# Cross-attention scores from 64-row products in both array halves, and the context turned head by head

**Trace summary.** How to read it: one execution, slowest core, us unless ns; L and a number is a source line. 1 busy time by engine, 2 the same in 40 slices (tenths; PEclk the granted TensorE clock), 3 DMA queues, 4 the chain that set the end, 5 groups by cost and what they waited for, 6 DMA issues and landing times. The chain is left out here.

```text
span 1092.2 us, 18723 instructions
## 1 busy us (share of the span) xinstructions
PE 834.0 (76%) x5795; PEld 752.7 (69%) x5796; DVE 709.0 (65%) x1591; ACT 451.4 (41%) x838; POOL 477.6 (44%) x729
## 2 busy tenths in 40 slices
PE   1799999999999527999999999999950000008994
PEld 0698998998999416999999999999940000007984
DVE  3477887887887515777777777777637880006773
ACT  3545645645644105555555455565311100004442
POOL 5323323323321226355555455554122207774775
PEclk9799999999999759999999999999955555558997
DMA  2800000000000273000011000000002001113331
GB/s 68 196 11 11 10 19 10 10 19 10 10 0 1 58 107 77 21 20 20 21 29 29 19 19 19 19 10 1 1 6 87 1 0 50 55 55 86 103 103 44
DMA packets 48674, 39.10 MB, mean 36 GB/s; under 512 B 7779, under 2 KB 41957, under 8 KB 48369
## 3 DMA queue, kind: packets, MB, share of 16 engines
q1 hardware_dynamic: 44048, 29.44, 11.6%
q0 software_dynamic: 4576, 9.06, 2.6%
HBM read 20.69 MB, written 13.78 MB: 32 GB/s over the span
## 5 line engine op out<-in xcount | busy, mean ns | idle before, releaser
L341 POOL TENSOR_SCALAR kexp<-self_kt,gmask,bkg 64x512 f32<-64x512 f32 x64 | 48.8, 789 | 188.6 <-ACT self_kt L594 188.6
L416 PE MATMUL self_sc<-kexp,qexp 128*128 128x256 f32 x512 | 128.6, 396 | 0.9 <-issue 0.9
L416 PE MATMUL cross_sc<-kexp,qexp 128*128 128x256 f32 x512 | 123.1, 384 | 1.1 <-issue 1.1
L455 PE MATMUL cross_po<-vb,cross_pts 128*128 128x36 f32 x1024 | 121.8, 277 | 2.0 <-DVE cross_c L733 2.0
L455 PE MATMUL self_po<-vb,self_pts 128*128 128x36 f32 x1024 | 122.0, 277 | 1.6 <-DVE ctx L733 1.6
L455 PEld LDWEIGHTS self_po<-vb,self_pts 128*128 128x128 f32 x1024 | 121.5, 195 | 1.9 <-DVE ctx L733 1.9
L455 PEld LDWEIGHTS cross_po<-vb,cross_pts 128*128 128x128 f32 x1024 | 121.0, 194 | 2.3 <-DVE cross_c L733 2.3
L639 ACT ACTIVATE cross_pts<-cross_pt 128x512 f32<-128x512 f32 x128 | 68.9, 589 | 106.2 <-PE cross_pt L428 106.2
L709 DVE TENSOR_REDUCE cross_mx<-cross_sc 128x16 f32<-128x1024 f32 x64 | 78.4, 1225 | 52.7 <-PE cross_sc L416 51.8
L416 PEld LDWEIGHTS self_sc<-kexp,qexp 128*128 128x128 f32 x512 | 96.0, 195 | 18.9 <-issue 8.4
L416 PEld LDWEIGHTS cross_sc<-kexp,qexp 128*128 128x128 f32 x512 | 94.8, 193 | 18.6 <-issue 8.5
(11 more groups left out here) (193 smaller groups left out, 1708.6 us busy)
## 6 DMA issues: line engine op xcount, KB each, us to landing
sorted_rows<-pad SPq DMA_DIRECT2D x1, 4686.0 KB, 22.1
row<-sorted_rows SPq DMA_DIRECT2D x71, 66.0 KB, 1.9
self_xin<-x_tiles_dram SPq DMA_DIRECT2D x16, 256.0 KB, 2.8
cross_xin<-x_rows_dram SPq DMA_DIRECT2D x16, 256.0 KB, 2.6
cross_ct<-ctx_turned_dram SPq DMA_DIRECT2D x16, 256.0 KB, 2.6
ctxt<-ctx SPq DMA_DIRECT2D x56, 64.0 KB, 3.3
w<-w_dram SPq DMA_DIRECT2D x2, 1024.0 KB, 6.6
out_dram<-orow,row POOLq DMA_INDIRECT x71, 2.3
```

The source lines that it names most:

```text
L341: nc.gpsimd.tensor_scalar(m.kexp[64:128, fu, :, 1, g, :], kt[64:128, :].rearrange("p (b k) -> p b k", b=UB), m.gmask[64:128, g:g + 1], m.b ...
L416: last = nc.tensor.matmul(sc[c % 2][:, jj, :, b, :], m.qexp[:, u, 2 * c + b, 2 * jj:2 * jj + 2, :], m.kexp[:, u, 2 * c + b, jj, :, :], sta ...
L455: last = nc.tensor.matmul(po[:, 2 * OW * 2 * h:2 * OW * 2 * (h + 1)], pts[:, c % 2, jj, g, :], m.vb[:, u, c, h, :, :, :], start=True, stop ...
```

**Timings so far.**

| | before |
|---|---|
| median of 3 runs | 1091.1 us (1091.03 to 1091.27) |
| the profiled execution | 1094.42 us, its span 1092.2 us |
| PE busy | 834.0 us (76%) |
| PEld busy | 752.7 us (69%) |
| DVE busy | 709.0 us (65%) |
| ACT busy | 451.4 us (41%) |
| POOL busy | 477.6 us (44%) |
| cross score products | 123.1 us in 512 instructions of 128x256 |
| transfers that turn the context, on SP | 56, of 64 KB, 3.3 us to landing |

**Task.**

```python
x = x + _L0_attn_ref(_layernorm(x, axis=-1), ...)
x = x + _L0_xattn_ref(_layernorm(x, axis=-1), ctx_1024, ctx_1024, mask_1x1xSxS2_ik0, ...)
x = x + _L0_ffn_ref(_layernorm(x, axis=-1), ...)

def _L0_xattn_ref(query, key, value, mask, wq, bq, wk, bk, wv, bv, wo, bo):
    q = query @ wq.T + bq
    k = key @ wk.T + bk
    v = value @ wv.T + bv
    ...
    scores = jnp.einsum('bhqd,bhkd->bhqk', q, k) / math.sqrt(D_HEAD)
    scores = jnp.where(mask == 0, jnp.float32(-1000000000.0), scores)
    attn = jax.nn.softmax(scores, axis=-1)
    out = jnp.einsum('bhqk,bhkd->bhqd', attn, v)
    out = out.transpose(0, 2, 1, 3).reshape(b, s, D_MODEL)
    return out @ wo.T + bo
```

**Modification.** In the cross stage the constant rows are gone. `qx` and `kx` are dense in the partitions: rows 0 to 63 hold the classes of `jj` = 0, rows 64 to 127 those of `jj` = 1, and each score product contracts over 64 rows. The mask comes first, as one bfloat16 product of 512 columns per `jj` over 64 rows that starts the accumulation. Spreading the keys takes 4 operations on 128 partitions (2 on ScalarE, 2 on GpSimd) and not 8 on 64. The context of one head is turned by 4 transfers of 16 rows each; the first 3 heads after head 0 are issued before the load for unit 2, the others between it and the load for unit 3. Keys and values of unit 0 are projected ahead of the loop.

```diff
--- before.py
+++ after.py
@@ -33,6 +33,7 @@
 ROUNDS = BITS // 2
 SHARE = CAP // 4
 PAIRS = B // 2
+POOL_GROUPS = (1, 2)
 RING = 12
 EPS = 1e-5
 MASKED = -1e30
@@ -225,9 +226,12 @@
             ct = s.sb(pre + "ct", [P, 2, UT * P])
             yctx = s.sb(pre + "yctx", [P, UT, B])
             x2 = s.sb(pre + "x2", [P, UT, D])
-            ctx_moved = [sem(f"ctx_moved{j}") for j in range(2)]
-            laid = sem("laid")
-            ctx_moved_by_pool = sem("ctx_moved_by_pool")
+            first_by_act = sem("first_by_act")
+            head_moved = [sem(f"head{i}_moved") for i in range(4)]
+            even_moved, odd_moved = sem("even_moved"), sem("odd_moved")
+            laid, q_cleared = sem("laid"), sem("q_cleared")
+            dupb = s.sb(pre + "dupb", [P, 2 * T], BF16)
+            maskb = s.sb(pre + "maskb", [P, 2 * G * T], BF16)
             stats2 = s.sb(pre + "stats2", [P, UT, 6])
             moments2 = s.sb(pre + "moments2", [P, UT, 2])
             rstd2, veps2, negmean2 = (s.sb(pre + n, [P, UT]) for n in ("rstd2", "veps2", "negmean2"))
@@ -238,6 +242,8 @@
                 sem(n) for n in ("xn2_turned", "xn2_copied", "logits_ready", "logits_read", "kept", "x2_kept"))
             c2 = s.sb(pre + "c2", [P, UB, H // 2, HD])
             c2t = s.sb(pre + "c2t", [P, UT, UB // 2, 2, T // UT])
+        by_pool = len(POOL_GROUPS) if cross else G
+        by_act = G - len(POOL_GROUPS) if cross else G
         wq, wk, wv = (m.wqkv[:, n_att, w, :] for w in range(3))
         block = stack.enter_context(nc.Block())
 
@@ -245,12 +251,11 @@
 
             return po[:, 0:2 * OB].rearrange("p (h b j w) -> p b h j w", b=2, h=H // 2, j=2)
 
-        def turn_context(eng, j, q, moved):
-
-
-            rows = 64 * j + 16 * q
-            for d in range(HD):
-                eng.dma_start(m.ctxt[d:P:HD, H // 2 * j:H // 2 * (j + 1), q, :], m.ctx[rows:rows + 16, :, d, :]).then_inc(moved, 16)
+        def turn_context(eng, i, quarters, moved):
+
+            for q in quarters:
+                rows = 64 * (i // (H // 2)) + 16 * q
+                eng.dma_start(m.ctxt[:, i, q, :], m.ctx[rows:rows + 16, i % (H // 2), :, :]).then_inc(moved, 16)
 
         def keys_in(fu):
 
@@ -301,13 +306,17 @@
 
             load(0, 0)
             if cross:
-                for q in range(UT - 1):
-                    turn_context(sp, 0, q, ctx_moved[0])
+                turn_context(sp, 0, (0, 1), head_moved[0])
             load(1, 1)
             if cross:
-                for q in range(UT):
-                    turn_context(sp, 1, q, ctx_moved[1])
+                for i in range(1, 4):
+                    turn_context(sp, i, range(UT), head_moved[i])
             load(2, 0)
+            if cross:
+                for i in range(4, H // 2):
+                    turn_context(sp, i, range(UT), even_moved)
+                for i in range(H // 2, H):
+                    turn_context(sp, i, range(UT), odd_moved)
             load(3, 1)
             if not cross:
 
@@ -337,6 +346,12 @@
             def spread_k(f, fu):
 
                 wait_apart(pool, k_copied, f + 1)
+                if cross:
+                    for g in POOL_GROUPS:
+                        nc.gpsimd.tensor_scalar(m.kx[:, fu, :, g, :], kt[:, :].rearrange("p (b k) -> p b k", b=UB),
+                                                m.gmask[:, g:g + 1], m.bkg[:, n_att, g:g + 1], ALU.mult, ALU.add)\
+                            .then_inc(k_ready_by_pool, 1)
+                    return
                 for g in range(G):
                     nc.gpsimd.tensor_scalar(m.kexp[64:128, fu, :, 1, g, :], kt[64:128, :].rearrange("p (b k) -> p b k", b=UB),
                                             m.gmask[64:128, g:g + 1], m.bkg[64:128, n_att, g:g + 1], ALU.mult, ALU.add)\
@@ -346,11 +361,14 @@
             def move_ctx(i):
 
                 if known(i) and i == 0:
-                    turn_context(pool, 0, UT - 1, ctx_moved_by_pool)
-                    pool.wait_ge(ctx_moved_by_pool, 16 * HD)
-                    pool.wait_ge(ctx_moved[0], 16 * HD * (UT - 1))
-                if known(i) and i == 2:
-                    pool.wait_ge(ctx_moved[1], 16 * HD * UT)
+                    pool.wait_ge(head_moved[0], 16 * 2)
+                    pool.wait_ge(first_by_act, 16 * 2)
+                if known(i) and 0 < i < 4:
+                    pool.wait_ge(head_moved[i], 16 * UT)
+                if known(i) and i == 4:
+                    pool.wait_ge(even_moved, 16 * UT * (H // 2 - 4))
+                if known(i) and i == 5:
+                    pool.wait_ge(odd_moved, 16 * UT * (H // 2))
                 wait_apart(pool, y_ready, i)
                 nc.gpsimd.tensor_copy(yctx[:, :, :], m.ctxt[:, bass.ds(i, 1), :, :].rearrange("p o q b -> p (o q) b"))\
                     .then_inc(y_copied, 1)
@@ -381,11 +399,7 @@
                     nc.gpsimd.tensor_copy(x_of(m, z), x2[:, :, :]).then_inc(x2_kept, 1)
                     wait_apart(pool, x2_kept, z + 1)
                     normalize_rows(z, x2, moments2, negmean2, veps2, rstd2, x2, moments2_ready, rstd2_step, xn2_turned, xn2_ready)
-                if live(f, UNITS):
-                    if live(i, UNITS):
-                        wait_apart(pool, x_biased, i + 1)
-                    if live(z, UNITS):
-                        wait_apart(pool, xn2_ready, UT * (z + 1))
+                if live(f, UNITS) and not (known(f) and f == 0):
                     spread_k(f, fu)
                 if live(i, UNITS):
                     normalize_x(i, u)
@@ -394,7 +408,10 @@
                     for src, col in ((moments2[:, :, 0], MEAN), (rstd2[:, :], RSTD)):
                         nc.gpsimd.tensor_copy(m.rows[:, bass.ds(z, 1), :, col].rearrange("p o q -> p (o q)"), src).then_inc(kept, 1)
 
-            if not cross:
+            if cross:
+                nc.gpsimd.memset(m.qx[:, :, :, :, :], 0.0).then_inc(q_cleared, 1)
+                spread_k(0, 0)
+            else:
                 normalize_x(0, 0)
             units(pool, cross_unit if cross else self_unit)
 
@@ -406,10 +423,22 @@
                 wait(pe, shifted, n - 1)
                 if c == 0:
                     wait(pe, q_ready, su + 1)
-                    wait(pe, k_ready, G * (su + 1))
-                    wait(pe, k_ready_by_pool, G * (su + 1))
+                    wait(pe, k_ready, by_act * (su + 1))
+                    wait(pe, k_ready_by_pool, by_pool * (su + 1))
                     if cross and known(su) and su == 0:
-                        pe.wait_ge(laid, 2 * NPAIR)
+                        pe.wait_ge(laid, 2)
+                if cross:
+                    for jj in range(NPAIR):
+                        r = slice(64 * jj, 64 * jj + 64)
+                        nc.tensor.matmul(sc[c % 2][:, jj, :, :, :].rearrange("p g b k -> p (g b k)"), dupb[r, :], maskb[r, :],
+                                         start=True, stop=False)
+                    for b in range(2):
+                        for jj in range(NPAIR):
+                            r = slice(64 * jj, 64 * jj + 64)
+                            last = nc.tensor.matmul(sc[c % 2][:, jj, :, b, :], m.qx[r, u, 2 * c + b, :, :], m.kx[r, u, 2 * c + b, :, :],
+                                                    start=False, stop=(b == 1))
+                    last.then_inc(scores_ready, 1)
+                    return
                 for jj in range(NPAIR):
                     for b in range(2):
 
@@ -474,7 +503,8 @@
                 nc.tensor.matmul(turned_bank(1), wk, keys_in(fu), start=True, stop=True).then_inc(k_done, 1)
 
             def project_v(f, fu):
-                wait(pe, q_ready, f + 1)
+                if not (cross and known(f) and f == 0):
+                    wait(pe, q_ready, f + 1)
                 for t in range(UT):
                     last = nc.tensor.matmul(job[:, P * t:P * t + P], keys_in(fu)[:, P * t:P * t + P], wv, start=True, stop=True)
                 last.then_inc(v_done, 1)
@@ -489,7 +519,7 @@
                 elif c == 0 and live(su + 2, UNITS):
                     if known(su) and su < 2:
                         wait(pe, x1_ready, su + 2)
-                        wait(pe, v_ready, 2 * (su + 1))
+                        wait(pe, v_ready, 2 * max(su + 1, 1))
                     wait(pe, o_added, su - 1)
                     wait(pe, y_copied, su + 3)
                     for q in range(UT):
@@ -501,7 +531,7 @@
                         if known(su) and su >= UNITS - 2:
                             pe.wait_ge(o_added, su - 1)
                     project_q(f)
-                if c == 2 and live(f, UNITS):
+                if c == 2 and live(f, UNITS) and not (cross and known(f) and f == 0):
                     project_v(f, fu)
                 z = su - 2
                 if cross and c == 3 and live(z, UNITS):
@@ -522,7 +552,8 @@
                         pe.wait_ge(c_loaded[fu], loads_done(su + 1, 0) if known(su) else loads_done(su, fu == 0))
                     else:
```

(50 more changed lines are left out.)

**After the run.** New time over old: 0.968, so faster.

The changed kernel takes 1057.0 us (median of 4 runs, 1052.5 to 1060.2) against 1091.2 us before: the ratio is 0.968, with an interval of 0.965 to 0.972. The profiled execution took 1057.73 us, its span 1055.9 us, against a span of 1092.2 us.

The account below looks back on a forecast made before the run. TensorE was taken to bound the kernel where the products change. 24 us saved on products plus 7 at the stage's head (18 less 11 given back) made 31 us off, predicting 1060 us, range 1036 to 1084.

Parts of the forecast that it names:

- TensorE bounds the loop: Where the cross stage's products change, TensorE bounds the kernel: busy 366.6 of 370 us at full clock, VectorE 278.9.
- VectorE did follow: Cross-stage loop: VectorE needs about 4.4 us of a pair's new 5.5 us and so follows TensorE.
- The fewer key spreads on ScalarE and GpSimd: Cross stage: the fewer key spreads lie off the path; no saving was counted for them.
- The halves overlap for float32: Score products: the array halves overlap only partly, about five slots of 0.22 us, 1.1 us a pair instead of 1.73.
- The products' sum: A pair's score and mask products: 1.3 us, 1.35 with switching, against 1.73; 0.38 saved per pair, 24 us in all.
- switching: TensorE, a pair's products in the cross stage: switching raises their time from 1.3 to 1.35 us.
- The mask's product: One bfloat16 mask product costs a quarter of a 0.86 us float32 product, 0.22 us, the two of a pair overlapping.
- The earlier start of the stage, 18 us: Head of the cross stage: fewer context transfers put the first copy near 381, first scores near 397, 18 us saved.
- 11 us given back at the x for unit 3: 48 transfers delay unit 3's x to near 432, its addition due near 421; about 11 us lost, leaving 7.

**Why the prediction was right in direction and size, and which steps missed.**

The prediction said 1060 us (1036 to 1084) and faster; the kernel takes 1057.0 us. There are two causes of about equal worth: products of the two array halves run at the same time, and the cross stage starts earlier, because fewer and better chosen transfers of the context stand ahead of its first unit. Of the 36.3 us between the two profiled executions, 16.9 lie ahead of the first scores and 17.8 between the first and the last. With all score products put into one half the kernel took 1123.5 us (one execution; the kernel before took 1094.0 us beside it). With the old transfers put back it took 1076.7 us, 0.984 of the time before against 0.968 for the whole change.

That the total came so near is in part luck. It was 24 us for the products and 18 for the earlier start, less 11 given back at a late load, together 31. The first two were nearly right; the 11 were wrong (0.4 measured), and stood in for about 5 us that were lost elsewhere and that the prediction did not have.

**TensorE bounds the loop: right.** It was busy 366.6 of 370 us before and 326.6 of 330 us after. VectorE did follow, with less slack: over the 64 pairs it sat idle 29.7 us before taking the maximum of the scores, where it had been 52.7 us. The fewer key spreads on ScalarE and GpSimd, priced at nothing, were off the path in the loop: what TensorE saves on its own rows is the whole 0.345 us of a pair.

**The halves overlap for float32: right, and more fully than I thought.** I expected that the two instructions of one float32 product block each other, so that only the second of one and the first of the next could meet, five slots for eight instructions (a slot is the 0.216 us from one instruction's start to the next). The records show four slots: two instructions start within 3 ns of each other, the next two 0.216 us later. Even when the program lists all products of one half first, the other half's first product, the mask's, starts 0.01 us after the first float32 instruction, and a pair needs just one slot more (1.41 us against 1.19 us). With all ten instructions of a pair in one half they start one by one, 0.216 us apart, and take 2.26 us. The Trainium skill's page "TensorE: Matmul & The Clock Gate", Part 3, says that products in distinct row groups run concurrently, with starts about 4 ns apart; this trace agrees, with 3 ns, and for float32. The same part says that matmuls start and end strictly in program order. The run that lists all products of the lower half first shows otherwise: there the upper mask product started ahead of three instructions of the lower half that the program lists before it, and the measurement decides.

**The products' sum: right by two misses that cancel.** I put the products and the mask at 1.3 us and switching at 0.05 us, together 1.35 us against 1.73 us. Measured are 1.19 us and about 0.2 us. The second part is seen at both ends of the block: the group ahead of it lasts 0.56 us (504.26 to 504.82) where the same four transposes took 0.47 us, and the group behind it, the eight gate products, 0.91 us (506.01 to 506.92) where it took 0.81 us. Another 0.1 us stands inside the 1.19 us, since five slots are 1.08. So the halves overlap more than I said, and switching costs about 0.3 us and not 0.05. The same groups in the kernel before:

```profile
500.29 0.64 PE L542 MATMUL cross_pt<-consts,cross_c 128*128 128x128 f32 x4
500.76 1.89 PE L416 MATMUL cross_sc<-kexp,qexp 128*128 128x256 f32 x8
502.49 0.95 PE L512 MATMUL cross_job<-wg,cross_xn2t 128*128 128x8 f32 x8
503.30 1.07 PE L428 MATMUL cross_pt<-consts,cross_sh 128*128 128x128 f32 x8
```

The weight loads tell the same story (one line of the kernel before, then three of the changed kernel):

```profile
514.93 0.41 PEld L470 LDWEIGHTS cross_job<-cross_xnt,wqkv 128*128 128x128 f32 x2
```

```profile
516.79 0.10 PEld L433 LDWEIGHTS cross_sc<-cross_maskb,cross_dupb 64*128 64x128 bf16 x2 [0.76 <-issue]
516.79 0.85 PEld L438 LDWEIGHTS cross_sc<-kx,qx 64*128 64x128 f32 x8
517.97 0.30 PEld L499 LDWEIGHTS cross_job<-cross_xnt,wqkv 128*128 128x128 f32 x2 [0.33 <-issue]
```

Before, the first weights of the group behind were loaded 0.2 us ahead of its matmul (514.93 against 515.14); now that load, of 128 rows, comes only when the block of 64-row products is through, at 517.97, together with its matmul. The Trainium skill's page "TensorEngine Tiling (Array Packing)", Key Properties, says that changing the tiling mode drains TensorE; the gaps at either end agree. No run changed the number of switches alone, so that cause is read from the trace and not tested. The net is 0.345 us a pair, 22 us in 64 pairs, where I had said 0.38 and 24 us.

**The mask's product, put at 0.22 us a pair: its slot is right, its net price is not.** With the mask products left out the kernel became 6.6 us faster and not 14. Without them the second two float32 instructions start 0.32 us behind the first two instead of 0.216, so the mask's slot seems to cover the first load of float32 weights as well.

**The earlier start of the stage, 18 us: right.** The first context copy came at 380.4 (said: 381), the first scores at 398.6 (said: 397), 16.9 us earlier. With only the transfers put back they came at 414.6, so about 16 us of it are the transfers'; the early keys and values alone leave under 1 us.

**11 us given back at the x for unit 3: the step that failed.** 48 transfers stand ahead of that load, and I had them end at 428, the x ready at 432 and the addition that wants it due at 421. They took 32 us, not 36 (391.2 to 423.2, 0.67 us each instead of 0.76), the x was ready at 427.4, and the addition was due at about 424.2. So VectorE waited 3.2 us; these two times take 7.8 us off the 11. Most of what was left did not reach TensorE, which had other products to run and waited 0.32 us. With that load issued ahead of the 48 transfers, the gap between the scores concerned shrank by 0.4 us, and the kernel was no faster (1058.8 us). The slack has an end: in that run the load for the next unit came late, VectorE waited 5.7 us for it and TensorE 3.25 us. So the path that I had charged exists, and what the prediction had wrong is its timing and its slack of 2.5 to 2.9 us.

**What took its place.** The sum of the true parts would be 22 + 17 = 39 us, and 34 are measured (36.3 between the profiled executions). The first eight pairs of the changed kernel take 44.3 us (43.5 before), where 0.345 us a pair should have saved 2.8, so 3.6 us are lost there. Part of it is TensorE's clock. Busy times by stretch of the changed kernel (the number right behind the busy times of the five engines is the granted clock):

```profile
385.00:400.00 15.00, 5.39 (x22) 3.96 (x24) 2.26 (x14) 3.31 (x5) 10.96 (x19) 0.61 0.48 88
398.00:405.00 7.00, 6.39 (x24) 4.39 (x24) 3.04 (x3) 1.15 (x2) 3.52 (x5) 0.53 0.73 102
405.00:411.00 6.00, 4.41 (x31) 2.79 (x30) 4.62 (x11) 4.95 (x8) 2.37 (x5) 1.00 0.61 88
411.00:415.00 4.00, 3.81 (x20) 3.81 (x20) 2.60 (x3) 0.92 (x3) 3.89 (x7) 0.57 0.73 103
415.00:421.00 6.00, 6.00 (x55) 5.45 (x56) 3.74 (x7) 2.32 (x4) 0.28 (x1) 1.00 0.73 103
```

From 398 to 405 us and from 411 to 415 us the granted clock is 0.53 and 0.57, so it is at 1.2 GHz, its lower level, for most of either, with TensorE busy. Ahead of the first TensorE was busy 5.39 of the 15 us from 385 to 400, ahead of the second 4.41 of 6. That alone does not decide it, as the run with the load for unit 3 first shows in the same stretches:

```profile
405.00:411.00 6.00, 4.22 (x34) 3.33 (x33) 5.80 (x13) 3.73 (x7) 3.11 (x7) 1.00 0.00 0
411.00:415.00 4.00, 4.00 (x37) 3.55 (x36) 2.53 (x6) 1.98 (x4) 3.57 (x5) 1.00 0.69 137
```

TensorE idled as much there, and the clock stayed up. What a fall costs is plain: the third pair takes 8.35 us in the changed kernel and 8.36 us in the run without mask products, where the clock fell too, and 6.70 us in the runs where it stayed up. That is 1.65 us of the 3.6. Another 0.4 us is the late x. The rest, about 1.6 us, is not resolved.

**What to carry to other kernels.**

Where float32 products need only 64 rows, split them over both halves of the array, each half with its own bank: instructions then started two by two here, and the second of two cost nothing, while half-row products in one half alone saved nothing (0.216 us each, as before). Count about 0.3 us for each such block among full-row products, 0.1 ahead of it and 0.2 at its end, so keep blocks long. A bfloat16 product that is needed anyway cost 0.13 us at the front of the block instead of its slot of 0.22; leaving it out is still cheaper. When transfers stand ahead of a load, price their delay by what the bounding engine waits for and not by the whole wait of the engine that wants the data (here 2.5 to 2.9 us of it did not reach TensorE), and have a stage's first input moved by few transfers that carry just what its first unit needs.

**What the runs showed of the hardware that was not expected.**

The order in which a program lists the products of two halves matters little: with all of the lower half first, the upper half started 0.01 us after the lower half's first float32 instruction, and the block took 1.41 us. Strictly in the listed order only one instruction of each half could have met, and the block would have taken about 2.05 us (an estimate: nine slots of 0.216 us and the 0.1 us at its end).

One float32 product of 256 columns is two instructions of 0.216 us whether it covers 64 rows or 128; a bfloat16 product of 512 columns takes one such slot, a quarter of the 0.86 us of a float32 product as wide.

The changed kernel's executions spread over 7.6 us (1052.5 to 1060.2), those of the kernel before over 1.4 us beside it and over 3.7 us in all (1091.0 to 1094.7). Where the clock falls during the broken first pairs differs from one execution to the next, which the 1.65 us above is an example of. The unchanged self-attention ended 3.0 us apart in two profiled executions (the next stage's first VectorE instruction starts at 372.6 us in the change, and at 369.6 us in the run with the load for unit 3 first), so the spread does not all come from there.
